# Two-layer graph network on one core: running sums taken one by one, and a node phase with its one-hots on ScalarE and h added on TensorE

**Profiler page.** One profiled execution on the slowest core, in us unless ns is written; L12 is line 12 of the kernel. 1 busy time (PEld: TensorE's weight loads), 2 busy tenths in 40 slices (PEclk: granted clock), 3 DMA queues, 4 the chain that ended last, 5 costly groups with the idle time before them and its releaser, 6 DMA issues.

```text
span 2163.0 us, 38661 instructions
## 1 busy us (share of the span) xinstructions
PE 1580.5 (73%) x7633; PEld 1190.5 (55%) x7633; DVE 1838.2 (85%) x3513; ACT 1114.6 (52%) x2496; POOL 1212.9 (56%) x1196
## 2 busy tenths in 40 slices
PE   3576776677677865511989888888989898998910
PEld 1344444445444545511777777776767777777710
DVE  5878888888888885995999999999999999999952
ACT  1333444344334431111777777777777777777720
POOL 6444554455445400004477777777777777777631
PEclk9878988898889987755999999999999999999955
DMA  6523232323223225145122222222222222222155
GB/s 189 173 59 69 66 68 66 67 67 68 68 65 67 67 55 131 47 119 142 54 78 56 74 64 67 76 56 78 55 78 55 78 56 77 65 68 79 32 150 151
DMA packets 287574, 173.10 MB, mean 80 GB/s; under 512 B 103618, under 2 KB 269406, under 8 KB 287384
## 3 DMA queue, kind: packets, MB, share of 16 engines
q1 hardware_dynamic: 230100, 143.95, 23.4%
q0 software_dynamic: 38240, 9.70, 4.6%
q10 hardware_dynamic: 19142, 18.56, 2.6%
HBM read 104.85 MB, written 68.07 MB: 80 GB/s over the span
## 4 chain that ended last, share of the span: by engine, by line
DVE 31%; PE 18%; issue 18%; DMA 13%; POOL 8%; SPq 7%; ACT 3%; DVEq 2%; POOLq 0%; ACTq 0%
DMA arena<-in_dst_dram 7%; POOL ft_tab L717 4%; DVE arena L1363 4%; POOL arena L707 3%; PE psum L772 3%; DVE arena L1326 3%; PE psum L762 3%; PE psum L782 2%; DMA out_dram<-arena 2%; DVE arena L1605 2%; DVE arena L1630 2%; SPq L587 2%; DVE arena L1652 1%; SPq L617 1%; DVE arena L1613 1%
## 5 line engine op out<-in xcount | busy, mean ns | idle before, releaser
L676 POOL DMA_INDIRECT arena<-in_x_dram,arena x392 | 391.5, 999 | 354.6 <-DMA arena<-in_x_dram 224.3
L707 POOL DMA_INDIRECT arena<-x_tab,arena x392 | 379.2, 967 | 323.3 <-DMA arena<-in_src_cols_dram 204.9
L717 POOL DMA_INDIRECT ft_tab<-arena x392 | 423.7, 1081 | 131.6 <-issue 111.8
L1605 DVE TENSOR_TENSOR arena<-psum,arena 128x512 f32<-128x512 f32 x392 | 267.2, 683 | 25.1 <-PE psum L867 21.2
L909 PE MATMUL psum<-arena 128*128 128x256 f32 x784 | 236.4, 393 | 42.2 <-ACT arena L1116 42.0
L762 PE MATMUL psum<-w_sb,arena 128*128 128x256 f32 x784 | 219.4, 412 | 41.9 <-ACT arena L970 27.8
L1630 DVE TENSOR_TENSOR_SCAN arena<-arena,psum 128x256 f32<-128x256 f32 x392 | 245.5, 667 | 0.0
L867 PE MATMUL psum<-wstack,arena 99*128 99x512 bf16 x392 | 151.0, 386 | 124.0 <-DMA arena<-in_dst_dram 114.7
L920 PE MATMUL psum<-arena 128*128 128x256 f32 x784 | 202.3, 381 | 2.3 <-DVE arena L1613 2.3
L898 PE MATMUL psum<-arena 128*128 128x256 f32 x784 | 201.8, 380 | 0.0
L1363 DVE SCALAR_TENSOR_TENSOR arena<-arena,psum 128x136 f32<-128x136 f32 x391 | 138.2, 353 | 68.0 <-PE psum L772 36.8
(11 more groups left out here) (197 smaller groups left out, 3463.5 us busy)
## 6 DMA issues: line engine op xcount, KB each, us to landing
agg_tab<-arena SPq DMA_DIRECT2D x392, 68.0 KB
arena<-flag_tab SPq DMA_DIRECT2D x49, 512.0 KB
arena<-in_dst_dram SPq DMA_DIRECT2D x49, 512.0 KB
row_tab<-arena SPq DMA_DIRECT2D x784, 4.0 KB
agg_tab<-arena ACTq DMA_DIRECT2D x4, 1666.0 KB, 17.1
arena<-agg_tab SPq DMA_DIRECT2D x8, 816.0 KB, 4.8
arena<-in_x_dram SPq DMA_DIRECT2D x50, 128.0 KB, 2.2
arena<-in_x_dram,arena POOLq DMA_INDIRECT x392
```

Of the source, the lines that this page charges most:

```text
L676: pool.indirect_dma_start(out=xin[q][:, b, t, :], out_offset=None, in_=x, in_offset=bass.IndirectOffsetOnAxis(ap=src0[q][:, b * CT + t:b * ...
L707: pool.indirect_dma_start(out=rows1[b][:, t, :], out_offset=None, in_=x1_tab, in_offset=bass.IndirectOffsetOnAxis(ap=src1[b][:, t:t + 1], ...
L717: pool.indirect_dma_start(out=ft_tab, out_offset=bass.IndirectOffsetOnAxis(ap=sc1[b][:, t:t + 1], axis=0), in_=fts[b][:, t, :], in_offset= ...
L1605: V.tensor_tensor(En[k % 8][:, t, :, :].rearrange("p m (o i) -> p m o i", i=C), bank[t][0:P, :].rearrange("p (m o i) -> p m o i", m=2, i=C ...
```

**Old kernel.**

| what | value |
|---|---|
| time, median of 3 runs | 2166.62 us (2160.12 to 2167.12) |
| the profiled execution | 2164.86 us, span 2163.0 us |
| VectorE (DVE) busy | 1838.2 us, 85% |
| TensorE (PE) busy | 1580.5 us, 73% |
| ScalarE (ACT) busy | 1114.6 us, 52% |
| GpSimd (POOL) busy | 1212.9 us, 56% |
| in 300 to 600 us (layer 0) | DVE 250.82, PE 218.83, ACT 123.87; granted TensorE clock 0.89 |
| in 850 to 950 us (node phase) | DVE 94.37, PE 49.94, ACT 16.32; granted TensorE clock 0.70 to 0.71 |

**Task.**

```python
h = jnp.maximum(_layernorm(x, axis=-1), 0.0)
# layer 0
hid = silu(edge_attr_8 @ W1 + b1)                       # 8 -> 64
We  = (hid @ W2 + b2).reshape(-1, 16, 16)
msg = jnp.einsum('ei,eio->eo', h[src], We)
summed = jax.ops.segment_sum(msg, dst, num_segments=N_NODES)
cnt    = jax.ops.segment_sum(jnp.ones_like(dst, dtype=x.dtype), dst, num_segments=N_NODES)
out = summed / jnp.maximum(cnt, 1.0)[:, None] + h @ root + bias
out = _layernorm(out, ln_w, ln_b)
x = x + silu(out + h)
# layer 1: h again from x, weights from edge_attr_16, a softmax over the edges of each target, x = x + the weighted sum
```

**Patch.** In layer 0 `accumulate` takes one tile where it took a part of three, the semaphore of the running sums counts tiles, and VectorE's order puts other work between two running sums. TensorE's `place_msg` of parts 0 and 1 comes ahead of the transposes and of the weight steps 2 and 3; the hidden layer of the next chunk comes after these, and part 2 ahead of the root product. In the node phase the one-hots go to ScalarE (a square and a ReLU) with two buffers, the spread messages have two buffers as well, the block's sums use one half of PSUM where they used both in turn, and TensorE adds h to the normalised rows in the other half, from which ScalarE's SiLU reads. Some tiles move in SBUF.

```diff
 # TensorE, chunk of layer 0
                 weights(i, q, b, 0)
                 weights(i, q, b, 1)
+                if not first:
+                    place_msg(c - 1, 1 - b, 0)
+                    place_msg(c - 1, 1 - b, 1)
...
                 ins.then_inc(l0_ht, 1)
-                for s in range(2):
-                    if not first:
-                        place_msg(c - 1, 1 - b, s)
-                    weights(i, q, b, 2 + s)
-                    if s == 0 and not last:
-                        hidden(c + 1, 1 - b)
+                weights(i, q, b, 2)
+                weights(i, q, b, 3)
+                if not last:
+                    hidden(c + 1, 1 - b)
+                if not first:
+                    place_msg(c - 1, 1 - b, 2)
...
                 ins.then_inc(l0_root, 1)
-                if not first:
-                    place_msg(c - 1, 1 - b, 2)
 # TensorE, node phase
+            def plus_h(k):
+                j, n = blocks(k)
+                pe.wait_ge(n_z, k + 1)
+                if k >= 1:
+                    pe.wait_ge(n_silu, k)
+                else:
+                    pe.wait_ge(n_msgB, 1)
+                for u in range(0, n * LC, 512):
+                    cols = slice(j * LC + u, j * LC + min(u + 512, n * LC))
+                    at_ = bank[4 + u // 512][:, 0:min(512, n * LC - u)]
+                    pe.matmul(at_, ident_sb[:, :], rr[:, cols], start=True, stop=False)
+                    ins = pe.matmul(at_, ident_sb[:, :], hb[:, cols], start=False, stop=True)
+                ins.then_inc(n_zh, 1)
+            for k in range(NB):
+                block_sums(k)
+                if 0 <= k - NB // 2 < NB // 2:
+                    plus_h(k - NB // 2)
+            for k in range(NB // 2, NB):
+                plus_h(k)
 # in block_sums
-                wait_pos(pe, n_row, k - 1)
+                if k >= 1:
+                    pe.wait_ge(n_mean, k)
 # ScalarE, node phase
+            def block_hot(k):
+                j, n = blocks(k)
+                if k >= 2:
+                    act.wait_ge(n_B, k - 1)
+                for t in range(n):
+                    ins = nc.scalar.activation(hotB[k % 2][:, t, :], count_sb[:, :], ACT.Square, bias=nhiB[:, j + t:j + t + 1])
+                ins.then_inc(n_hotq, 1)
+                act.wait_ge(n_hotq, k + 1)
+                nc.scalar.activation(hotB[k % 2][:, 0:n, :], hotB[k % 2][:, 0:n, :], ACT.Relu, bias=1.0, scale=-1.0
+                                     ).then_inc(n_hot, 1)
 # in silu
-                nc.scalar.activation(r, r, ACT.Silu).then_inc(n_silu, 1)
+                nc.scalar.activation(rr[:, j * LC:(j + n) * LC], psum[:, 4 * 512:4 * 512 + n * LC], ACT.Silu
+                                     ).then_inc(n_silu, 1)
 # VectorE, chunk of layer 0
                 if b == 0:
                     rows_scaled(i, q)
-                message(i, q, b, 0)
-                message(i, q, b, 1)
-                if not first:
-                    accumulate(*before(i, q, b), 0)
-                message(i, q, b, 2)
-                if not first:
-                    accumulate(*before(i, q, b), 1)
+                products(i, q, b, 0)
+                sums(i, q, b, 0)
+                products(i, q, b, 1)
+                running(0)
+                sums(i, q, b, 1)
+                running(1)
+                products(i, q, b, 2)
+                running(2)
+                sums(i, q, b, 2)
+                running(3)
                 if b == 1:
-                    rows_centred(*((i + 1, 0) if q else (i, 1)))
+                    nxt = (i + 1, 0) if q else (i, 1)
+                    m = row_sums(*nxt)
+                    running(4)
+                    rows_less_mean(*nxt, m)
+                    running(5)
+                    products(i, q, b, 3)
+                    m = places(i, q, b)
+                    sums(i, q, b, 3)
+                    running(6)
                     split(i, q, 0)
-                elif not first:
-                    split(*((i, 0) if q else (i - 1, 1)), 1)
-                message(i, q, b, 3)
-                if not first:
-                    accumulate(*before(i, q, b), 2)
-                spread(i, q, b)
+                else:
+                    products(i, q, b, 3)
+                    running(4)
+                    m = places(i, q, b)
+                    sums(i, q, b, 3)
+                    running(5)
+                    if not first:
+                        split(*((i, 0) if q else (i - 1, 1)), 1)
+                    running(6)
+                spread(i, q, b, m)
+                running(7)
 # VectorE, node phase
-                V.tensor_tensor(hotB[:, 0:n, :], hiB[:, j:j + n].rearrange("p (j a) -> p j a", a=1).broadcast_to([P, n, P]),
-                                count_sb[:, :].rearrange("p (a h) -> p a h", a=1).broadcast_to([P, n, P]), ALU.is_equal)
...
-                V.tensor_tensor(r, r, rows(hb, k), ALU.add).then_inc(n_z, 1)
```

More of the change, by code:

```diff
@@ L40 @@
 PAIRS = -(-NCH // 2)
-LINKS0 = 50
+LINKS0 = 30
 EPS = 1e-5
@@ L111, in gnn_kernel @@
         lnw_sb = sb("lnw_sb", [P, C])
-        wf_sb = sb("wf_sb", [C + 1, 2 * W])
-        wres = sb("wres", [C + 1, 2 * W])
-        wpart = sb("wpart", [C + 1, 3, 2 * W], BF16)
         wstack = sb("wstack", [6 * C + 3, 2 * W], BF16)
@@ L122, in gnn_kernel @@
         count_sb = sb("count_sb", [P, P])
-        hiB = sb("hiB", [P, NJ])
+        nhiB = sb("nhiB", [P, NJ])
         loB = sb("loB", [P, NJ])
         pickB = sb("pickB", [NJ, 1], I32)
-        ARENA = 30500
+        ARENA = 31968
         arena = sb("arena", [128, ARENA])
@@ L193, in gnn_kernel @@
         zero = carve(P, 512)
+        wf_sb = carve(C + 1, 2 * W)
+        wres = carve(C + 1, 2 * W)
+        wpart = carve(C + 1, 6 * W, BF16).rearrange("p (k n) -> p k n", k=3)
         assert place[0] <= base, place[0]
         place[0] = base
-        hotB = carve(P, JB * P).rearrange("p (j h) -> p j h", j=JB)
+        hotB = [carve(P, JB * P).rearrange("p (j h) -> p j h", j=JB)]
         bm = arena[0:NJ, place[0]:place[0] + P * C]
         nq = [carve(P, NN * C).rearrange("p (n c) -> p n c", n=NN) for _ in range(2)]
-        mxB = carve(P, JB * LM).rearrange("p (j l c) -> p j l c", j=JB, l=NL)
+        hotB.append(carve(P, JB * P).rearrange("p (j h) -> p j h", j=JB))
+        mxB = [carve(P, JB * LM).rearrange("p (j l c) -> p j l c", j=JB, l=NL) for _ in range(2)]
         msgB = carve(P, NJ * C).rearrange("p (j c) -> p j c", c=C)
@@ L204, in gnn_kernel @@
         nst = carve(P, 4 * 5 * NN).rearrange("p (k n) -> p k n", k=4)
-        nt = carve(P, NN * C).rearrange("p (n c) -> p n c", n=NN)
         cnt = carve(P, NN)
@@ L320, in gnn_kernel @@
         n_xin = sem2("n_xin")
+        n_hotq = sem("n_hotq")
+        n_hot = sem("n_hot")
+        n_mean = sem("n_mean")
+        n_zh = sem("n_zh")
         n_bm = sem("n_bm")
@@ L459, in put @@
                 c = 4 * i + 2 * q + b
-                sp.wait_ge(l0_acc, 3 * c + part + 1)
+                sp.wait_ge(l0_acc, 8 * c + min(3 * part + 3, CT))
                 for t in range(3 * part, min(3 * part + 3, CT)):
@@ L769, in place_msg @@
                 pe.wait_ge(l0_hot, c + 1)
-                wait_pos(pe, l0_acc, 3 * c + part - 1)
+                wait_pos(pe, l0_acc, 8 * c + (-2, 0, 3)[part])
                 for t in range(3 * part, min(3 * part + 3, CT)):
@@ L834, in _ @@
             pe.wait_ge(l0_rootc, NCH)
-            pe.wait_ge(l0_acc, 3 * NCH)
+            pe.wait_ge(l0_acc, 8 * NCH)
             for c in range(C):
@@ L839, in _, with block_sums @@
             ins.then_inc(n_bmT, 1)
-            for k in range(NB):
+            def block_sums(k):
                 j, n = blocks(k)
+                pe.wait_ge(n_hot, k + 1)
                 pe.wait_ge(n_mx, k + 1)
                 pe.wait_ge(n_in[k % 2], 16 * (k // 2 + 1))
-                if k == 1:
-                    pe.wait_ge(n_msgB, 1)
-                wait_pos(pe, n_row, k - 1)
+                if k >= 1:
+                    pe.wait_ge(n_mean, k)
                 for t in range(n):
-                    at_ = bank[4 * (k % 2) + t // 3][:, t % 3 * LM:(t % 3 + 1) * LM]
-                    pe.matmul(at_, hotB[:, t, :], mxB[:, t, :, :].rearrange("p l c -> p (l c)"), start=True, stop=False)
+                    at_ = bank[t // 3][:, t % 3 * LM:(t % 3 + 1) * LM]
+                    pe.matmul(at_, hotB[k % 2][:, t, :], mxB[k % 2][:, t, :, :].rearrange("p l c -> p (l c)"),
+                              start=True, stop=False)
                     ins = pe.matmul(at_, ident_sb[:, :], ag[k % 2][:, t * LM:(t + 1) * LM], start=False, stop=True)
                 ins.then_inc(n_B, 1)
+            def plus_h(k):
[17 more added lines that the diff above has]
+                plus_h(k)
             pe.wait_ge(s_wstack, 16 * 9)
@@ L1051, in _ @@
             act.wait_ge(s_zeroed_ft, 64)
+            act.wait_ge(s_wstack, 16 * 9)
             with act.Fori(1, PAIRS // 2 - 1) as i:
@@ L1058, in _ @@
```

(135 more changed lines are left out.)

**Outcome.** Change in run time: -4.2%.

| kernel | time, median | against before, 95% interval |
|---|---|---|
| before (one more run than above) | 2165.57 us | |
| changed | 2074.31 us (2072.52 to 2075.88); the profiled execution has a span of 2070.4 us | 0.9583 (0.9563 to 0.9602) |

The change takes 91 us off; 2106 us were forecast, with a range of 2070 to 2145. Three marks of the two traces divide the gain: the start of the first spread message of the node phase, the landing of the last rows of x that it stores, and the end of the span.

A forecast was written before the change was run, and what follows sets the result against it. VectorE was taken to set the pace in layer 0, partly waiting; a net 2.3 us over 24.5 pairs gives 56 us, the node phase 5: 2166.6 - 56 - 5 = 2106 us, range 2070 to 2145.

The forecast's parts named there:

- 3.5 us of a pair within reach: Layer 0, VectorE: 2.6 us of idle time ahead of running sums, with waits around them 3.5 us a pair, can go.
- Something comes back: Layer 0: the hidden layer moves later on TensorE, so ScalarE's squares end later and VectorE loses 1.2 us a pair.
- what the first step had left out: The first step is layer 0's estimate that 3.5 us of VectorE's waiting a pair can go.
- Node phase: Little of VectorE's relief is seen; last four blocks, paced by TensorE, lose about 5 us, others gain about 10: net 5.
- The way to be slower: TensorE adds h at half rate, costing the node phase 35 us; ScalarE's later one-hots eat layer 0's gain: 2190 us.
- Layer 1 untouched: Layer 1: the change was taken to leave its time as it was.

**Why the prediction was right, and where it was too small.**

**Direction and range held; layer 0's size did not.** The prediction gave 2106 us, 56 us of the gain to layer 0 and 5 to the node phase. Measured were 2074.31 us, 4 us inside the lower end of the range: both gains were larger than forecast, and only a wide range held them. With layer 0's change alone the kernel took 2083.6 us for 2165.95, so layer 0 brought 82 us and the node phase 9.

**The main cause of the outcome** is two new orders in layer 0, which ended 82.9 us earlier by the traces, of 92.6 us in all. TensorE used to stand 86.8 us of 400 before transposes that wait for VectorE's scaled rows, with the placing of finished messages queued behind them; VectorE then waited for these messages. With TensorE's new order and VectorE's old one in layer 0 the kernel took 2120.27 us, no wait of VectorE for TensorE is left in the list of its waits, and layer 0 ended 37.0 us earlier. VectorE took its running sums in threes, each behind the one that it needs. With VectorE's new order and TensorE's old one the kernel took 2121.34 us, and layer 0 ended 29.4 us earlier. Both kernels have the new node phase. The two gains make 66 us; the other 16 us or so (11 by the times) come only with both orders. TensorE's order is three moves (two placed parts ahead of the transposes, the hidden layer later, the third part ahead of the root product), which were not run apart: that the first of them counts is argued from the waits.

**"3.5 us of a pair within reach" was the term that was mis-sized.** So much of VectorE's time for a pair of chunks the prediction took to be waiting that could go: the idle time ahead of the running sums, 2.6 us a pair, and a little more. That idle time did go, 34.4 us of 400 to 0.9. But VectorE's busy time fell as well, from 25.7 to 23.5 us a pair with the same instructions: where an instruction needs nothing of the one ahead, it starts some 0.09 us before that one ends, so that a running sum between other work takes 0.26 us of the engine, and one behind a sum 0.35 and a wait of 0.15. The prediction took busy time as fixed. The net gain was 82.9 / 24.5 = 3.4 us a pair, and 2.7 us went to new waits, so the reach was 6.1 us: 2.6 of idle time ahead of the sums, 2.2 of busy time, and the rest gaps ahead of other instructions.

**A wait that the forecast did not count.** Each part of running sums ended with a wait for its own last sum, which the change leaves out. With TensorE's new order this wait costs 26 us: the kernel with TensorE's new order and sums in threes took 2094.35 us without it and 2120.27 us with it. With TensorE's old order leaving it out brought only about 6 us; VectorE then waited longer for placed messages (34.7 us of 400 instead of 15.1). The Trainium skill, "VectorE: DVE Perf Modes", "Rules for kernel authors", advises to minimise the count of operations and not the semaphores. This case's runs differ: the same operations with three waits a chunk more cost 26 us. The Trainium skill, same title, section "The DRAIN you can't avoid", also says that a next operation that is not held starts earlier. There the trace agrees, with 0.26 us from a 0.35 us sum to the next start.

**"Something comes back", 1.2 us a pair for ScalarE's squares, which come later with the hidden layer: right.** VectorE waits 15.3 us for them in 14.7 pairs, 1.0 us a pair. It takes both orders: with either one alone VectorE does not wait there (0.0 us). It was not the only wait: 24.7 us, 1.7 us a pair, go to waiting for the edge weights. Of these about 18 us stand before the first step of a pair's second chunk, whose weights come behind its hidden layer, the last placed part and the root product in TensorE's queue, and the rest before its third step, behind two placed parts and the transposes. That wait was not forecast; it cost less than what the first step had left out.

**Node phase: little of VectorE's 44 us (14.0 of one-hot, 14.1 of h, 15.9 of waiting) is seen, as forecast, but the gain was 12.7 us by the traces and not 5.** The first two stretches, parted by the starts of the normalising steps, gained 8.6 and 10.8 us (63.8 to 55.2 and 72.5 to 61.7), where 10 were forecast for both; the end lost 6.8 us (33.7 to 40.4), where 5 were. The prediction had TensorE pace the last four blocks. The pace there hardly differs, 7.02 us a block for 6.92, with ScalarE's SiLU in the chain because only one half of PSUM is left. The loss lies at the two ends: VectorE's first addition of x there came 13.0 us after the start of the stretch where it came after 10.5, behind a first addition of h that took TensorE 7.9 us, and the time from the third-last addition of x to the landing grew from 9.3 to 13.4 us. With h added by VectorE again the kernel took 2070.75 us, not slower than the changed one's 2074.31, and its node phase took 156.3 us by its trace for 157.3. The gain of the node phase comes from what is left, the one-hots on ScalarE and the two buffers; these two were not run apart. The sums of a block, which were to lose by waiting for the mean of the block before, wait 12.1 us for it in all; before, they waited 56.0 us for VectorE's one-hots and messages.

**The way to be slower was added up wrong.** With 35 us more in the node phase and layer 0's gain gone, 2166.6 us become 2202, where the prediction says 2190. No run was slower than the kernel before.

**Layer 1 untouched: yes.** It took 3.0 us more by the two traces, 1171.8 us for 1168.8; the eight traces of this case have 1167.9 to 1175.2 us for it, so that is within its spread.

**What to carry to other kernels.**

Look at the queue of an in-order engine for work that is ready behind work that waits, and at which engine waits for it in turn: 6.7 us of standing a pair on TensorE were visible in the waits before the change. A busy share is not a floor: a chain of small instructions that each need the one before costs its gaps and the overlap with its neighbours, so price it by start to start. Where two engines wait for each other, mending one can move the wait to the other, and the second mending can bring more than it would alone: here 29.4 and 37.0 us apart and 82.9 together.

**What the runs showed of the hardware that was not expected.**

VectorE's start-to-start time depends on the neighbour: 0.50 us from one running sum to the next that needs it, 0.26 us to one that doesn't, with 0.35 us shown as the duration in both.

TensorE's additions of h started slow after it had stood still. In the changed kernel it stood 15.2 us before the last blocks; the granted clock was 0.50 (1.2 GHz) from 862 to 865 us and 1.00 (2.4 GHz) from 867.5 to 869.5, and a pair of records went from 2.08 to 1.02 us:

```profile
861.78 2.08 PE L869 MATMUL psum<-arena,ident_sb 128*128 128x512 f32 x2 [15.20 <-DVE arena L1580]
863.64 1.91 PE L870 MATMUL psum<-hb,ident_sb 128*128 128x512 f32 x2
865.35 1.77 PE L869 MATMUL psum<-arena,ident_sb 128*128 128x512 f32 x2
866.96 1.02 PE L870 MATMUL psum<-hb,ident_sb 128*128 128x512 f32 x2
```

The first block's addition so took 7.9 us (861.78 to about 869.7), and the next 5.4 us (871.33 to about 876.7). Half the rate in every block, the forecast's way to be slower, did not come true: at the next block the granted clock was 1.00 (874 to 876 us).
